# Half-side means combined a step later, two rows side by side in the coefficient store, and read-backs ahead for the last image

## The chip, the cores and the metric

The program runs on one core of one Trainium2 chip. The metric is the device time of one execution in microseconds (us). The core has five engines that run their own instruction lists side by side and meet through semaphores: TensorE (PE, with weight loads shown apart as PEld), VectorE (DVE), ScalarE (ACT), GpSimd (POOL) and SyncE (SP), which here issues every DMA. Matmul results land in PSUM (8 banks of 128 x 512 fp32); everything else on the chip lies in SBUF (128 partitions).

## The reference

Four images of 64 channels, 256 x 256 fp32. A first layer convolves each channel with its own separable filter and adds a bias times the image; a second layer takes a 2D Haar transform, weights it, mixes the channels, soft-thresholds, sums two such branches, transforms back and adds its input:

```python
k = einsum('ijk,imk->ijmk', hx, hy)           # per channel: an outer product of two 256-tap filters
x = irfft2(rfft2(x, 512) * rfft2(k, 512)/512)[..., :256, :256] + x * bias
f1 = haar2d(x)                                # f1: 4 x 64 x 256 x 256
for i in range(2):
    f4 = einsum('bchw,oc->bohw', f1 * v[i], conv_w[i])
    acc = acc + sign(f4) * relu(abs(f4) - tau[i])
out = haar2d(acc, inverse=True) + x
```

The filters hx and hy come from two small sine networks, run once at the start.

## The kernel before, in words

**Units and items.** A *unit* is two channels of one half of an image's rows (128 x 2 x 256 elements); an image has 64 units, the first 32 of the upper half (h = 0), the next 32 of the lower (h = 1), and there are 256 in all. An *item* is four Haar rows of one half with all channels; there are 64 per image. `coef` holds one image's Haar rows: 256 Haar columns lie as 2 blocks of 128 partitions, and along the free side stand half, block, a group of two rows, the row in it and the channel: `coef[p, h, block, group, row, channel]`.

**The steps.** One loop over 349 steps runs on every engine, each with its own list of what it does in a step, written out by hand; `schedule()` says which unit or item stands at which step. With end(b) = 64 + 69 b, image b's units go forward in steps end-63 to end, its items in end-26 to end+4 (h = 0), end+5, end+6 (the coarsest rows) and end+7 to end+37 (h = 1), and its units go back in steps end+9 to end+72 (32 of each half). The next image's forward half begins at end+6, so a step mostly has a forward unit of one image and an inverse unit of the one before. The last image's inverse steps 280 to 343 have no forward unit beside them.

**A forward unit u:** PE `conv_rows` (lines 360, 361), ACT `take_rows`, PE `conv_cols` (370, 372), DVE `take_conv` (560: adds the bias term and frees the PSUM bank, for which the next `conv_cols` waits), SP `keep_conv` (295: the result goes to `conv_dram`, to be read back at the end), ACT/POOL/DVE split it into three bf16 parts (461, 652, 465, 580), PE `haar_rows` (383), ACT `take_coef` (471), which writes `coef`.

**An item k:** PE `haar_cols` (397, 398; the weights are 128 columns of `coef`, the two rows of a group with their 64 channels), ACT `take_spec` (478, 479), PE `mix_channels` (410, which waits until `scale` of the item before has freed its two banks), DVE `scale` (568), ACT `sign_and_size` (484, 485), POOL `diff` (659), DVE `soft` (575), POOL `add_branches` (666), which writes `coef`.

**An inverse unit v:** ACT `turn` (495) gathers two channels of all rows from `coef` into `turned`, PE `inv_cols` (419), ACT `cols_to_high` (501), DVE `cols_to_low` (584), PE `inv_rows` (427), DVE `take_done` (591), which adds the read-back, and SP `store` (304). The read-back (`load_resid`, 300) goes into `done`, a ring of 7 slots; it is issued four steps ahead and waits until the store out of its slot has landed.

**Between the halves.** The Haar transform across the two 128-column sides of a row is left over. For the rows of partition 0, `load_edge` (285) brings a quarter image of them (15 or 16 KB, two DMAs) to `edge`, DVE `combine_edge` (606, 607) takes sum and difference, `return_edge` (291) brings them back (two DMAs). There are four per image, n = 0 to 3, loaded at end-9, end+6, end+24 and end+39. n = 0 and n = 2 are combined and returned one step after their load, n = 1 and n = 3 in the step of their load, at the end of DVE's step. DVE `couple` (598 to 601) joins the coarsest rows of the two halves twice per image, at end+3 and, with `couple_sides` (615 to 618), at end+8; the second waits for the return of n = 1. `turn` waits for the second `couple` (h = 0) and for the return of n = 3 (h = 1).

**What sets the order around the change.** In a DVE step: the second `couple`, `cols_to_low`, the first `couple`, `soft`, `scale`, `take_done`, `take_conv`, `split_low`, `combine_edge`. In an ACT step: `cols_to_high`, `split_high`, `take_coef`, `turn` (of the next step), `sign_and_size`, `take_spec`, `take_rows`, `split_mid`. In an SP step: toeplitz loads, image loads, `keep_conv`, `store`, `load_resid`, `load_edge`, `return_edge`. An instruction that waits holds up everything behind it on its own engine.

## Time and profile before

| | us |
|---|---|
| runs of the kernel before (3) | 1973.07, 1974.91, 1975.95 |
| median | 1974.91 |
| the profiled execution, whole | 1972.54 |
| its span, first to last instruction | 1970.7 |
| PE busy in the span | 1820.7 (92%) |
| DVE, ACT, POOL busy | 1548.3, 1563.3, 1273.6 |

The profile is of one execution. A timeline row gives the start, the duration, the engine, the line of the kernel and what it writes and reads; in brackets stands how long the engine had been idle before it and what ended that. A row with x8 is eight instructions merged. A row of the waits gives the sum of one such wait over the span, how often it came and the longest. A row of the lines groups all instructions of one line.

### The profile page before, as it was taken

The page shows a single profiled execution, that of the slowest core. Times are in us where ns is not written, and L with a number is a line of the kernel's source. Part 1 is how long each engine was busy: PE and PEld are TensorE (multiplying, and loading weights), DVE is VectorE, ACT ScalarE, POOL GpSimd, SP SyncE. Part 2 cuts the span into 40 slices and gives each one's busy share as a digit, 9 for nine tenths or more (in the row PEclk, how much of TensorE's full clock was granted, in tenths as well). Part 3 has the DMA queues.
Part 4 walks back from the last instruction along what each step waited for, and adds up shares of the span by engine and source line. Part 5 has one row for each costly group of instructions (what it writes and reads, how often), then busy time and mean ns, then how long its engine had stood idle before and what let it go on. Part 6 is the DMA issues. An engine that isn't in the chain of part 4 may idle for free.

```text
span 1970.7 us, 45485 instructions
## 1 busy us (share of the span) xinstructions
PE 1820.7 (92%) x16912; PEld 1687.7 (86%) x16912; DVE 1548.3 (79%) x1886; ACT 1563.3 (79%) x2564; POOL 1273.6 (65%) x772
## 2 busy tenths in 40 slices
PE   5999998899989999799999999889998999968875
PEld 4889997899989999699988999789998999957764
DVE  3435667798868888798976888989985888979974
ACT  2657777799968888699987888779996888869975
POOL 1336888789845556698973566678983556667720
PEclk9999998999999999899999999999999999989989
DMA  6998774577788988377788888567778899614357
GB/s 200 272 273 232 221 222 141 161 224 225 228 258 257 252 249 249 111 218 231 228 263 233 248 250 259 159 185 227 223 229 261 252 250 253 194 56 129 121 178 228
DMA packets 291512, 426.18 MB, mean 216 GB/s; under 512 B 25888, under 2 KB 159584, under 8 KB 291296
## 3 DMA queue, kind: packets, MB, share of 16 engines
q1 hardware_dynamic: 291296, 423.27, 72.2%
q8 instruction: 139, 2.28, 0.5%
q14 instruction: 77, 0.63, 0.1%
HBM read 287.67 MB, written 134.48 MB: 214 GB/s over the span
## 4 chain that ended last, share of the span: by engine, by line
PE 73%; DVE 8%; DMA 8%; issue 4%; ACT 4%; POOL 1%; SPq 1%; ACTq 0%; DVEq 0%
PE ps L410 11%; PE ps L361 10%; PE ps L370 10%; PE ps L419 9%; PE ps L383 7%; PE ps L397 7%; PE ps L360 5%; PE ps L372 5%; PE ps L398 5%; PE ps L427 4%; DMA out<-done 3%; DMA toep_y<-taps_dram 2%; DVE mixed L568 2%; DVE mixed L575 2%; DVE cols L584 1%
## 5 line engine op out<-in xcount | busy, mean ns | idle before, releaser
L659 POOL TENSOR_TENSOR mixed<-mixed,t_sb 128x1024 f32<-128x1024 f32 x256 | 498.1, 1946 | 301.2 <-ACT mixed L485 298.8
L652 POOL TENSOR_TENSOR rest<-conv,parts 128x512 f32<-128x512 f32 x256 | 419.8, 1640 | 296.6 <-ACT parts L461 275.0
L575 DVE SCALAR_TENSOR_TENSOR mixed<-mixed,signs 128x1024 f32<-128x1024 f32 x256 | 448.9, 1753 | 5.8 <-POOL mixed L659 5.6
L560 DVE SCALAR_TENSOR_TENSOR conv<-img,bias_sb,ps 128x256 f32<-128x256 f32 x512 | 222.7, 476 | 236.0 <-PE ps L372 225.0
L666 POOL TENSOR_TENSOR coef<-mixed 128x512 f32<-128x512 f32 x256 | 370.6, 1448 | 15.8 <-DVE mixed L575 15.8
L410 PE MATMUL ps<-mix,spec 64*128 64x128 f32 x4096 | 304.8, 289 | 58.8 <-DVE mixed L568 50.7
L361 PE MATMUL ps<-toep_x,img 128*128 128x128 f32 x2048 | 339.5, 279 | 9.1 <-DMA toep_x<-taps_dram 6.0
L495 ACT COPY turned<-coef 128x512 f32<-128x512 f32 x256 | 288.5, 1127 | 57.9 <-issue 32.3
L410 PEld LDWEIGHTS ps<-mix,spec 64*128 64x128 f32 x4096 | 256.2, 191 | 90.6 <-issue 38.2
L568 DVE TENSOR_TENSOR mixed<-ps,v_sb 128x1024 f32<-128x1024 f32 x256 | 310.0, 1211 | 5.3 <-PE ps L410 5.3
L370 PE MATMUL ps<-toep_y,rows 128*128 128x256 f32 x1024 | 308.0, 382 | 6.0 <-DMA toep_y<-taps_dram 5.7
L419 PE MATMUL ps<-inv_half,turned 128*128 128x128 f32 x2048 | 278.7, 280 | 17.4 <-DVE cols L584 14.3
L361 PEld LDWEIGHTS ps<-toep_x,img 128*128 128x128 f32 x2048 | 284.3, 195 | 11.4 <-issue 11.0
L419 PEld LDWEIGHTS ps<-inv_half,turned 128*128 128x128 f32 x2048 | 262.1, 197 | 26.0 <-issue 14.7
L484 ACT ACTIVATE signs<-mixed 128x1024 bf16<-128x1024 f32 x256 | 273.2, 1067 | 6.4 <-DVE mixed L568 6.3
L580 DVE TENSOR_TENSOR parts<-rest,parts 128x512 bf16<-128x512 f32 x256 | 253.7, 991 | 22.3 <-ACT parts L465 21.6
L485 ACT ACTIVATE mixed<-mixed 128x1024 f32<-128x1024 f32 x256 | 268.7, 1049 | 0.0
L501 ACT CAST cols<-ps 128x512 fp32r<-128x512 f32 x256 | 151.7, 593 | 137.4 <-PE ps L419 136.7
L461 ACT CAST parts<-conv 128x512 bf16<-128x512 f32 x256 | 158.8, 620 | 106.3 <-DVE conv L560 83.6
L397 PE MATMUL ps<-fwd,coef 128*128 128x130 f32 x1024 | 230.9, 308 | 10.2 <-DVE coef L601 10.2
L591 DVE TENSOR_TENSOR done<-ps,done 128x512 f32<-128x512 f32 x256 | 175.7, 686 | 71.4 <-PE ps L427 46.9
L372 PEld LDWEIGHTS ps<-toep_y,rows 128*128 128x128 f32 x1024 | 194.9, 190 | 26.9
(43 smaller groups left out, 2819.9 us busy)
## 6 DMA issues: line engine op xcount, KB each, us to landing
toep_y<-taps_dram SPq DMA_DIRECT2D x256, 256.0 KB, 4.7
conv_dram<-conv SPq DMA_DIRECT2D x256, 256.0 KB, 5.4
img<-in_x SPq DMA_DIRECT2D x128, 512.0 KB, 5.6
done<-conv_dram SPq DMA_DIRECT2D x256, 256.0 KB, 4.7
out<-done SPq DMA_DIRECT2D x256, 256.0 KB, 4.6
img<-in_x SPq DMA_DIRECT2D x128, 256.0 KB, 4.2
toep_x<-taps_dram SPq DMA_DIRECT2D x128, 256.0 KB, 4.2
toep_x<-taps_dram SPq DMA_DIRECT2D x128, 128.0 KB, 3.6
```

The source lines that it names most:

```text
L361: last = mm(o, img[:, first + h, c, w], near[:, c, :], start=h == 0, stop=True, skip_group_check=True)
L370: mm(ps[:, B_CONV, o:o + SIDE], rows[:, u % 2, c, 0, :], toep_y[:, u % 2, c, ::-1], start=True, stop=False, skip_group_check=True)
L372: last = mm(ps[:, B_CONV, o + P:o + SIDE], rows[:, u % 2, c, 1, :], toep_y[:, u % 2, c, SIDE - 1:P - 1:-1], start=False, stop=True, skip_g ...
L397: mm(ps[:, spec_bank(k), o:o + EDGE], two_rows[0], fwd[:, 0, :], start=True, stop=False, skip_group_check=True)
L410: last = mm(v[:, gp, :, g, qb, :], spec[r, k % 2, g, qb * P:(qb + 1) * P], mix[r, :], start=True, stop=True)
L419: last = mm(ps[:, cols_bank(v), (c * NBLK + m) * P:(c * NBLK + m + 1) * P], turned[:, v % 2, c, m, :], inv_half[:, m, :], start=True, stop ...
L495: nc.scalar.copy(turned[:, v % 2, :, :, :].rearrange("p c b n -> p (b n) c"), coef[:, h, :, :, :, 2 * cp:2 * cp + 2].rearrange("p b g a c ...
L568: V.tensor_tensor(mixed[:, k % 3, :].rearrange("p (m g c) -> p g m c", g=2, c=CH), ps[:, B_MIX:B_MIX + 2, :].rearrange("p g (m c) -> p g m ...
L575: V.scalar_tensor_tensor(mixed[:, k % 3, :], mixed[:, k % 3, :], 0.0, signs[:, k % 2, :], ALU.max, ALU.mult).then_inc(soft_ready, 1)
L652: G.tensor_tensor(rest[:, :], conv[:, u % 2, :, :].rearrange("p c w -> p (c w)"), parts[:, u % 2, 0, :], ALU.subtract).then_inc(rest_ready, 1)
L659: G.tensor_tensor(v, v, t_sb[:, h * ITEMS + q, :].unsqueeze(2).to_broadcast([P, 16, CH]), ALU.subtract).then_inc(diff_ready, 1)
L666: G.tensor_tensor(coef[:, h, :, 2 * q:2 * q + 2, :, :].rearrange("p b g a c -> p g b (a c)"), v[:, 0], v[:, 1], ALU.add).then_inc(threshol ...
```

## The change

Five edits.

1. `combine_edge` and `return_edge` of n = 1 and n = 3 go one step later (`edge_schedule`), and on DVE every `combine_edge` stands ahead of `take_done` and no longer at the end of the step.
2. The second `couple`, with `couple_sides`, goes on DVE from the head of its step to behind `scale`.
3. `turn` goes on ACT to the end of its step.
4. In `coef` the two rows of a group become the innermost axis: `coef[p, h, block, group, channel, row]`. An item's column weights are then two groups with 64 channels of one row, read at every second element; `turn` and `take_coef` go channel by channel and write or read the row pair side by side; `add_branches` writes at every second element. The host's tables are permuted to fit.
5. The last image (LAST = 192 on) has 14 spare slots for read-backs beside the ring, in buffers of the forward half that are then free (`img`, `toep_x`, `toep_y`, `conv`, `rows`); its read-backs are issued 4 to 17 steps ahead.

```diff
+def result_slots():
+    uses, place = [0] * (RING + SPARE), {}
+    for v in range(N_UNITS):
+        n = (v - LAST) % (RING + SPARE)
+        slot = v % RING if v < LAST else (LAST + n) % RING if n < RING else n
+        place[v] = slot, uses[slot]
+        uses[slot] += 1
+    return place, uses
+def lead(v):
+    return 4 if v < LAST else 4 + min(SPARE - 1, (v - LAST) // 2)
...
-            turn_at[last_item + 2 if n % 2 else last_item + 3] = (b, n)
+            turn_at[last_item + 3] = (b, n)
...
-        coef = sb("coef", [P, 2, NBLK, 2 * ITEMS, 2, CH])
+        coef = sb("coef", [P, 2, NBLK, 2 * ITEMS, CH, 2])
...
             def load_resid(v):
+                slot, uses = result_place[v]
                 sp.wait_ge(kept[v % 2], 16 * (v // 2 + 1))
-                after(sp, stored[v % RING], 16 * (v // RING))
+                after(sp, stored[slot], 16 * uses)
+                if slot >= RING and uses == 0:
+                    sp.wait_ge(coef_ready, N_UNITS)
+                    for k in range(2):
+                        sp.wait_ge(kept[k], 8 * N_UNITS)
...
-                if step + 4 in inv_at:
-                    load_resid(inv_at[step + 4])
+                for v in [inv_at[step + k] for k in range(4, 4 + SPARE) if step + k in inv_at]:
+                    if inv_at.get(step + lead(v)) == v:
+                        load_resid(v)
...
-                    two_rows = [coef[:, h, m, 2 * q + g, :, :].rearrange("p a c -> p (a c)") for m in range(NBLK)]
+                    four = [coef[:, h, m, 2 * q:2 * q + 2, :, g].rearrange("p g c -> p (g c)") for m in range(NBLK)]
...
-                nc.scalar.copy(turned[:, v % 2, :, :, :].rearrange("p c b n -> p (b n) c"),
-                               coef[:, h, :, :, :, 2 * cp:2 * cp + 2].rearrange("p b g a c -> p (b g a) c")).then_inc(turned_ready, 1)
+                nc.scalar.copy(turned[:, v % 2, :, :, :].rearrange("p c b (g r) -> p c (b g) r", r=2),
+                               coef[:, h, :, :, 2 * cp:2 * cp + 2, :].rearrange("p b g c r -> p c (b g) r")).then_inc(turned_ready, 1)
...
-                if step + 1 in inv_at:
-                    turn(inv_at[step + 1])
                 if step in item_at:
                     sign_and_size(item_at[step])
...
+                if step + 1 in inv_at:
+                    turn(inv_at[step + 1])
...
-                G.tensor_tensor(coef[:, h, :, 2 * q:2 * q + 2, :, :].rearrange("p b g a c -> p g b (a c)"), v[:, 0], v[:, 1],
+                G.tensor_tensor(coef[:, h, :, 2 * q:2 * q + 2, :, :].rearrange("p b g c r -> p r b (g c)"), v[:, 0], v[:, 1],
```

DVE's order around n = 1 of the second image (steps 139 to 141), before. `edge<-edge` is `combine_edge`, `edge<-coef` with 128x128 opens `couple`, `conv<-img` is `take_conv`.

```order
L568 TENSOR_TENSOR mixed<-ps,v_sb 128x2x8x64
L560 SCALAR_TENSOR_TENSOR conv<-img,bias_sb,ps 128x256 x2
L606 TENSOR_TENSOR edge<-edge 30x128
L607 TENSOR_TENSOR edge<-edge 30x128
L575 SCALAR_TENSOR_TENSOR mixed<-mixed,signs 128x1024
L568 TENSOR_TENSOR mixed<-ps,v_sb 128x2x8x64
L560 SCALAR_TENSOR_TENSOR conv<-img,bias_sb,ps 128x256 x2
L580 TENSOR_TENSOR parts<-rest,parts 128x512
L598 TENSOR_TENSOR edge<-coef 128x128
```

The same place on DVE after:

```order
L600 TENSOR_TENSOR mixed<-ps,v_sb 128x2x8x64
L592 SCALAR_TENSOR_TENSOR conv<-img,bias_sb,ps 128x256 x2
L607 SCALAR_TENSOR_TENSOR mixed<-mixed,signs 128x1024
L600 TENSOR_TENSOR mixed<-ps,v_sb 128x2x8x64
L639 TENSOR_TENSOR edge<-edge 30x128
L640 TENSOR_TENSOR edge<-edge 30x128
L592 SCALAR_TENSOR_TENSOR conv<-img,bias_sb,ps 128x256 x2
L612 TENSOR_TENSOR parts<-rest,parts 128x512
L607 SCALAR_TENSOR_TENSOR mixed<-mixed,signs 128x1024
L600 TENSOR_TENSOR mixed<-ps,v_sb 128x2x8x64
L631 TENSOR_TENSOR edge<-coef 128x128
```

One `soft` and one `scale` now stand ahead of the combine, and one pair more ahead of `couple`; one `take_conv` is still behind each of the two.

SP's queue around n = 3 of the first image (steps 103 and 104), before. `edge<-coef` is the load, `coef<-edge` the return.

```order
L300 DMA done<-conv_dram 128x512
L285 DMA edge<-coef 30x1x128 x2
L291 DMA coef<-edge 1x30x128 x2
L261 DMA toep_x<-taps_dram 128x2x256
L266 DMA toep_y<-taps_dram 128x2x256
L245 DMA img<-in_x 128x1024
L295 DMA conv_dram<-conv 128x512
L304 DMA out<-done 128x512
L300 DMA done<-conv_dram 128x512
```

The same place in SP's queue after:

```order
L331 DMA done<-conv_dram 128x512
L311 DMA edge<-coef 30x1x128 x2
L287 DMA toep_x<-taps_dram 128x2x256
L292 DMA toep_y<-taps_dram 128x2x256
L271 DMA img<-in_x 128x1024
L321 DMA conv_dram<-conv 128x512
L335 DMA out<-done 128x512
L331 DMA done<-conv_dram 128x512
L317 DMA coef<-edge 1x30x128 x2
```

The return has gone behind six other DMAs of the next step, two of which (`img` and `conv_dram`) wait for that step's `take_conv`, which on DVE stands behind the combine.

SP's queue at the end, last image, before: stores and read-backs take turns in both, but after the read-backs run out earlier, and only stores are left.

```order
L300 DMA done<-conv_dram 128x512
L304 DMA out<-done 128x512
L300 DMA done<-conv_dram 128x512
L304 DMA out<-done 128x512 x6
```

The end of SP's queue after:

```order
L331 DMA rows<-conv_dram 128x512
L335 DMA out<-done 128x512
L331 DMA done<-conv_dram 128x512
L335 DMA out<-done 128x512 x4
L335 DMA out<-img 128x512 x6
L335 DMA out<-toep_x 128x512 x2
L335 DMA out<-toep_y 128x512 x2
L335 DMA out<-conv 128x512 x2
L335 DMA out<-rows 128x512 x2
L335 DMA out<-done 128x512
```

What moved: the last read-back is issued 13 steps earlier, so that the last 19 stores have none between them; before it was the last 6.

## Rows read from the trace of the kernel before

**Rows 1.** Busy time by stretch: window, length, engines' busy us (x instructions), clock, DMA share, GB/s

```profile
590.00:740.00 150.00, 150.00 (x1441) 141.28 (x1440) 127.74 (x144) 125.09 (x206) 86.81 (x60) 1.00 0.90 253
1780.00:1875.00 95.00, 80.18 (x756) 71.90 (x754) 94.14 (x93) 88.39 (x137) 72.02 (x45) 1.00 0.39 125
1902.00:1922.00 20.00, 19.95 (x134) 17.65 (x133) 17.00 (x27) 20.00 (x28) 0.00 (x0) 1.00 0.77 232
1925.00:1958.00 33.00, 22.69 (x142) 18.93 (x142) 18.01 (x28) 21.97 (x28) 0.00 (x0) 1.00 0.79 225
```

**Rows 2.** Waits over the whole span: sum in us, times, longest

```profile
DVE edge L606 <- DMA edge<-coef: 49.3, 12, 7.6
DVE done L591 <- DMA done<-conv_dram: 19.6, 15, 2.4
```

**Rows 3.** Timeline, first image, steps 103 to 105, around n = 3

```profile
566.43 1.78 SPq L285 DMA_DIRECT2D edge<-coef  x2
...
571.81 0.28 DVE L606 TENSOR_TENSOR edge<-edge 30x128 f32<-30x128 f32 x1 [7.50 <-DMA edge<-coef]
572.32 1.66 SPq L291 DMA_DIRECT2D coef<-edge  x2
573.42 0.85 DVE L560 SCALAR_TENSOR_TENSOR conv<-img,bias_sb,ps 128x256 f32<-128x256 f32 x2
...
575.55 1.09 ACT L495 COPY turned<-coef 128x512 f32<-128x512 f32 x1 [9.96 <-issue]
580.84 1.06 PE L419 MATMUL ps<-inv_half,turned 128*128 128x128 f32 x8
```

**Rows 4.** Timeline, second image, steps 139 to 142, around n = 1

```profile
824.40 0.28 DVE L606 TENSOR_TENSOR edge<-edge 30x128 f32<-30x128 f32 x1 [6.49 <-DMA edge<-coef]
827.30 2.08 PE L410 MATMUL ps<-mix,spec 64*128 64x128 f32 x16 [5.91 <-DVE mixed L568]
828.47 0.27 DVE L598 TENSOR_TENSOR edge<-coef 128x128 f32<-128x128 f32 x1
831.74 1.20 DVE L575 SCALAR_TENSOR_TENSOR mixed<-mixed,signs 128x1024 f32<-128x1024 f32 x1
839.62 1.06 PE L419 MATMUL ps<-inv_half,turned 128*128 128x128 f32 x8
```

**Rows 5.** Timeline, last image, steps 279 and 280, the second couple

```profile
1752.30 0.29 DVE L598 TENSOR_TENSOR edge<-coef 128x128 f32<-128x128 f32 x1 [1.96 <-POOL coef L666]
1754.85 1.10 ACT L495 COPY turned<-coef 128x512 f32<-128x512 f32 x1 [5.10 <-DVE coef L618]
```

**Rows 6.** Lines: shapes, count, busy us, mean ns of one, idle before and releasers

```profile
L495 ACT COPY turned<-coef 128x512 f32<-128x512 f32 x256 | 288.5, 1127 | 57.9 <-issue 32.3 <-DVE coef L618 14.9 <-DMA coef<-edge 10.7
L471 ACT COPY coef<-ps 128x512 f32<-128x512 f32 x256 | 155.6, 608 | 0.3 <-PE ps L383 0.3
L666 POOL TENSOR_TENSOR coef<-mixed 128x512 f32<-128x512 f32 x256 | 370.6, 1448 | 15.8 <-DVE mixed L575 15.8
L397 PEld LDWEIGHTS ps<-fwd,coef 128*128 128x128 f32 x1024 | 158.6, 195 | 41.8 <-DVE coef L601 11.0 <-issue 1.8
L575 DVE SCALAR_TENSOR_TENSOR mixed<-mixed,signs 128x1024 f32<-128x1024 f32 x256 | 448.9, 1753 | 5.8 <-POOL mixed L659 5.6
```

**Rows 7.** Timeline, last image's inverse units: two PE steps, the last units

```profile
1876.83 1.05 PE L419 MATMUL ps<-inv_half,turned 128*128 128x128 f32 x8
1878.19 1.05 PE L419 MATMUL ps<-inv_half,turned 128*128 128x128 f32 x8
...
1958.05 1.05 PE L419 MATMUL ps<-inv_half,turned 128*128 128x128 f32 x8
1962.26 1.19 PE L427 MATMUL ps<-cols,inv_blk 128*128 128x512 f32 x2 [0.54 <-DVE cols L584]
1966.31 0.69 DVE L591 TENSOR_TENSOR done<-ps,done 128x512 f32<-128x512 f32 x1 [2.36 <-DMA done<-conv_dram]
```

**Rows 8.** The chain that ended last, its end: start, us, what

```profile
1897.42 2.07 PE ps L419 x8
...
1919.63 4.35 DMA out<-done
```

More of the change, by code:

```diff
@@ L68, in cols_bank @@
 def cols_bank(v):
-    return B_ROWS if v >= N_UNITS - 2 * UNITS and v % 2 else B_COLS
+    return B_ROWS if v >= LAST and v % 2 else B_COLS
 def done_bank(v):
-    return B_CONV if v >= N_UNITS - 2 * UNITS and v % 2 else B_DONE
+    return B_CONV if v >= LAST and v % 2 else B_DONE
 def users(bank, n):
     return n if n and bank(n - 1) == bank(n) else n - 1
+def result_slots():
[8 more added lines that the diff above has]
+    return 4 if v < LAST else 4 + min(SPARE - 1, (v - LAST) // 2)
 def schedule():
@@ L225, in after, with result @@
                 eng.wait_ge(s, n)
+        spare = ([img[:, k, :, :] for k in range(6)] + [tile[:, k, :, :] for tile in (toep_x, toep_y, conv) for k in range(2)] +
+                 [rows[:, k, :, :, :].rearrange("p c m i -> p c (m i)") for k in range(2)])
+        assert len(spare) == SPARE
+        def result(v):
+            slot = result_place[v][0]
+            return done[:, slot, :, :] if slot < RING else spare[slot - RING]
         block = ctx.enter_context(nc.Block())
@@ L326, in _ @@
                     return_edge(*edge_back_at[step])
-            for s in range(RING):
-                sp.wait_ge(stored[s], 16 * len(range(s, N_UNITS, RING)))
+            for s in range(RING + SPARE):
+                sp.wait_ge(stored[s], 16 * result_uses[s])
         @block.tensor
@@ L588, in take_done @@
                 dve.wait_ge(done_psum, v + 1)
-                dve.wait_ge(resid_loaded[v % RING], 16 * (v // RING + 1))
-                result = done[:, v % RING, :, :].rearrange("p c w -> p (c w)")
-                V.tensor_tensor(result, ps[:, done_bank(v), :], result, ALU.add).then_inc(done_ready, 1)
-            coarse = [coef[:, h, :, 0, 0, :] for h in range(2)]
+                slot, uses = result_place[v]
+                dve.wait_ge(resid_loaded[slot], 16 * (uses + 1))
+                V.tensor_tensor(result(v), ps[:, done_bank(v), :].rearrange("p (c w) -> p c w", c=2), result(v),
+                                ALU.add).then_inc(done_ready, 1)
+            coarse = [coef[:, h, :, 0, :, 0] for h in range(2)]
             def couple(b, before, steps, ready):
@@ L608, in combine_edge @@
                                 ).then_inc(edge_ready, 1)
-            side = [coef[0:1, :, m, 0:2, :, :].rearrange("p h g a c -> p h (g a c)") for m in range(NBLK)]
+            side = [coef[0:1, :, m, 0:2, :, :].rearrange("p h g c r -> p h (g c r)") for m in range(NBLK)]
             def couple_sides(b):
@@ L620, in _ @@
             for step in range(STEPS):
-                for b in range(BATCH):
-                    if step == last_forward_step(b) + 8:
-                        dve.wait_ge(edge_back, 32 * (4 * b + 2))
-                        couple(b, lambda: dve.wait_ge(thresholded, b * 2 * ITEMS + ITEMS + 1), split_step, side_step)
-                        couple_sides(b)
                 if step - 1 in inv_at:
@@ L635, in _ @@
                     scale(item_at[step + 1])
+                for b in range(BATCH):
+                    if step == last_forward_step(b) + 8:
+                        dve.wait_ge(edge_back, 32 * (4 * b + 2))
+                        couple(b, lambda: dve.wait_ge(thresholded, b * 2 * ITEMS + ITEMS + 1), split_step, side_step)
+                        couple_sides(b)
+                if step in edge_turn_at:
+                    combine_edge(*edge_turn_at[step])
                 if step - 2 in inv_at:
@@ L641, in _ @@
                     split_low(fwd_at[step - 1])
-                if step in edge_turn_at:
-                    combine_edge(*edge_turn_at[step])
         @block.gpsimd
```

24 lines of the change are left out of this document (13 added, 11 removed).

## The prediction

> **What bounds the kernel now.** I read the busy time by stretch first, since a share over the whole span mixes stages. In a stretch with forward and inverse units side by side PE is busy 150.00 of 150 us: there it is the bound, and what DVE (127.74), ACT (125.09) or POOL (86.81) save or lose by a few tenths a step costs nothing. While the last image's items run without forward units, DVE is busy 94.14 of 95. Behind them, with inverse units alone, ACT is busy 20.00 of 20 for a while, and then nobody is: PE 22.69 of 33 [rows 1]. So the edits can only pay at the seams between these stages and in the last image. The waits come next: DVE's combine waited 49.3 us for the edge load in 12 of 16 cases [rows 2]. At the seams I read the timeline, and for the end the chain of waits.
>
> **The wait at n = 3 (steps 103 to 105 and twice more).** SP begins the load at 566.43, it has landed at 571.81, after DVE idled 7.50; the return is issued at 572.32, ACT's copy for the lower half starts at 575.55 (3.2 us after that issue, with 9.96 of idle), and its column inverse stands on PE at 580.84 [rows 3]. After the change the load isn't issued or landed sooner, and one step is hardly longer than what it takes to land, so DVE still arrives early and waits until 571.8. What goes: `cols_to_low` of that step, and on ACT `take_rows`, are ahead of the wait, so PE gets a `conv_cols` further. What comes: `take_done` and `take_conv` (0.85) are still behind the combine, about 1.5 us, and the return is now queued behind an image load and a `keep_conv` that wait for this `take_conv`, and behind a store and a read-back. Two issues of SP took 1.66 together [rows 3], so four cost up to 3.3; since most of their time is not serial here I take 1.6. The return is then issued at 571.8 + 0.5 + 1.5 + 1.6 = 575.4, the copy starts at 578.6 and lasts 0.6, and the column inverse stands at 579.2 in place of 580.84: 1.6 gained. Ends: with no issue cost and the whole DMA hidden it would be the 7.5 of idle; with 3.3 of issue cost nothing. I take 1.6, three times: -4.8.
>
> **The wait at n = 1 (steps 139 to 142 and twice more).** The load lands at 824.40 after 6.49 of idle on DVE; `soft` and `scale` stood behind it, so PE's mix waited 5.91 until 827.30; `couple` ran from 828.47 to 831.8 (where `soft` begins at 831.74), and PE's first column inverse stood at 839.62 [rows 4]. After: `soft` and `scale` pass ahead of the combine and the mix waits no more, but `take_conv` of the next step is behind it, done at 824.4 + 0.5 + 0.85 = 825.8. The return, behind this `take_conv` and two to three issues (1.2), goes out at 827.0 and is there at 830.2. The couple, by then at the head of DVE's queue, runs from 830.2 to 833.5; the next `take_conv` (0.85) follows at 834.4, PE's `conv_cols` (about 0.9, as the eight matmuls of rows 3) at 835.3, and the column inverse stands there: 4.3 earlier than 839.62. DVE then has one `soft` (1.20 alone) less done than before; PE's next mix waits for it, and I give back 1.2. So 3.1, three times: -9.3, with ends of 0 (the wait only moves to `take_conv`) and 5.9.
>
> **The last image's start.** The same order without forward units: the couple waits 1.96 for POOL at 1752.30 with `soft` and `scale` behind it, and ACT's copy waits 5.10 for it with an item's sign and size behind [rows 5]. After, these go ahead. The couple itself comes about 1 us later, since its return does. Of the 5.1 I take 4.0; ends 0 and 5.1.
>
> **n = 0 and n = 2.** These combines stood at the end of the step and mostly didn't wait (12 waits of 16 in all, the long ones those of n = 1 and n = 3). Now they come some 2 us earlier in DVE's list and will wait about that long ahead of `take_conv`. In the PE-bound stretch DVE idles 22 of 150 us [rows 1], some 1 us a step, which hides the half. I take +0.4 for each of the 7 or 8: +3. Ends 0 and +8.
>
> **Two rows side by side.** `turn` takes 1127 ns for 512 elements, `take_coef` 608 for as many [rows 6]; the first writes successive elements 1 KB apart, the second writes pairs. After, `turn` writes in sequence and reads pairs: I take 0.6, with ends of 0.59 and 1.13 if the paired read was what cost. The Trainium skill's page SBUF — State Buffer, section "Door 1: The DMA port swizzle", says that SBUF wants two accesses to each 16-byte line for full rate, and by it the old write pays and the new one doesn't; no run shows it yet. ACT isn't the bound except at the end, so this counts only there. `add_branches` (1448 mean, much of it contention with DVE) and the weight loads of an item (195) [rows 6] get a step of two elements; no row shows such a step, and I take no change (rivals below).
>
> **The last image's items.** 27 steps are bound by DVE. `soft` takes 1753 on average [rows 6] and 1.20 when POOL is idle [rows 4]. With `turn` behind sign and size, POOL's `diff` starts up to 1.1 earlier and overlaps `soft` otherwise: between 0 and 27 x 0.55 = 15 gained. POOL is busy 72.02 of 95 and DVE's `soft` must meet it anyhow, so I take 3. The Trainium skill's page SBUF — State Buffer, section "Who interferes with whom", has GpSimd and a DVE operation with two SBUF inputs exclude each other. By that these 3 us would be nothing, as 23 times 1.20 and POOL's 72.02 already exceed the 95; that they exceed it also says that the exclusion isn't whole.
>
> **The end.** ACT-bound, 134 matmuls in 20 us at 10 a unit are 1.49 per unit; later 142 in 33 us are 2.32 [rows 1]. There the chain is nine links of "store landed, then the read-back into its slot" (4.35 for the first) [rows 8], and `take_done` waits 19.6 for read-backs [rows 2]. With spare slots this goes, and with `turn` at 0.6 ACT needs about 1.1 a unit; PE's own work is next, 1.36 a unit where nothing waits (1876.83 to 1878.19) [rows 7]. From the column inverse at 1897.42 [rows 8] to the last at 1958.05 [rows 7] are 31 units in 60.6; at 1.42 they take 44, 16.6 less. From 1958.05 to the end of the span, 1970.7, are 12.6; without the last read-back (`take_done` at 1966.31 waits 2.36) it is 1.05 + 0.6 + 0.7 + 1.19 + 0.7 + a landing of 4.35, with gaps some 9.2: 3.4 less. SP: about 33 stores and 14 read-backs of 0.262 MB are left at the start, 12.3 MB, and at 253 GB/s [rows 1] 49 us, just the 44 + 9 there are; so DMA takes the place of the wait if it slows. I take -20; ends -12 (225 GB/s, copy unchanged) and -23.
>
> **Sum.** -4.8 - 9.3 - 4.0 + 3 - 3 - 20 = -38.1. From the profiled execution, 1972.5, that is 1934.4; the median of the runs is 2.4 above that execution, so 1937.
>
> **Rivals.**
> - *The waits only move.* `take_conv` stands behind the combine and behind the couple as before, and the return gets later; then the seams give nothing: 1937 + 18 = 1955. For it: the load lands no sooner. Against: `soft`, `scale` and `take_rows` do pass. Chance 0.15.
> - *The end is bound by DMA or the copy stays at 1.1 us:* the end gives 12, 1945. For it: 0.79 of the DMA engines' time at 225 GB/s [rows 1]. Chance 0.18.
> - *POOL's write at every second element is slower.* At half as much again on 1.27 or so of its own, 0.6 an item; the first image's lone forward steps (some 27, where POOL is nearly full) and the last image's 27 lose 0.3 each: +17, 1954. Chance 0.10.
> - *Slower than before: weights at a step of two load slower.* One place: PE, the eight loads of an item in the PE-bound steps, some 220 items. Eight matmuls take up to 1.05 [rows 7]; if loads at double time set their pace, that is +1.05 an item, 231 us, about 2168; with half of it 2050. It decides from 38 / 220 = 0.17 an item, 22 ns a load. For it: PE has no slack there, and no row shows a stepped load. Against: eight bytes are two elements. The Trainium skill's page SBUF — State Buffer, section "Door 1: The DMA port swizzle", by its rule on lines leaves two elements to a line at this step and so speaks against it. Chance 0.07.
> - *The copy late in the step frees `soft` of POOL:* 11 more, 1926. Chance 0.13.
> - The forecast: 0.37.
>
> **Range and chances.** 1915 to 1958 takes in all but the slow weights and the ends of several terms at once. A change under 0.2% (4 us) could not be told from none here. Faster: all cases but the weights and a tenth part of the others' mishaps, 0.90; same 0.02; slower 0.08.
>
> **What the profile after would show.** `turn` near 600 ns, `add_branches` and the weight loads as before; the combine's waits still some 5 us at n = 1 and n = 3 and new ones of 2 at n = 0 and 2; PE's mix not waiting at n = 1; the copy's wait at n = 3 still near 10; inverse units at the end 1.4 apart, with no wait of `take_done` for a read-back. The forecast is wrong if weight loads pass 220 ns, or the units at the end stay over 1.6 apart.

## The result, and the profile after

The changed kernel takes 1960.60 us (median of 5 runs, 1957.86 to 1963.61), the kernel before 1973.07 in the same series (1969.11 to 1975.95): a ratio of 0.9938, 95% interval 0.9920 to 0.9955. It is 12.5 us faster; the forecast's sum was 38.1. The profiled execution has a span of 1961.8 against 1970.7.

The step numbers are the same in both kernels, so the two traces can be cut at the end of PE's last matmul in a step and each stretch compared. Below, after minus before in us. The n = 1 and n = 3 seams are steps 70 to 73 and 102 to 106 of the first image and their like; "first couple" is steps 64 to 70, 135 to 136, 204 to 205, 273 to 274; the last image's items 274 to 308; the end from 312.

```
stretch            forecast   measured   by image
n = 1 seams           -9.3       -2.8     -0.1  -2.0  -0.7
n = 3 seams           -4.8      +13.8     +5.2  +3.0  +4.6  (last image, steps 308 to 312, +1.0)
first couples          0        -10.5     -2.2  -2.6  -3.6  -2.0
last image            -7         -1.7     start -1.6, items -3.2, n = 2 at step 298 +3.1
the end              -20        -17.9
all other steps       +3 (n = 0, 2)  +10.2
sum                  -38.1       -8.9
```

So the gain at the end came, and the seams gave no gain: n = 1 and n = 3 together lose 11.0. Two things that the forecast did not hold, one gain (the first couples) and one loss (the other steps) of 10 us each, nearly cancel; that is luck.

In the kernel before, PE waited at n = 3 too, but for another reason. DVE's `cols_to_low` stood behind the combine, and PE's column inverse of the step waited 4.98 for it:

```profile
573.04 2.00 PE L419 MATMUL ps<-inv_half,turned 128*128 128x128 f32 x8 [4.98 <-DVE cols L584]
```

The inverse at 580.84 in [rows 3] is the next step's, and PE did not idle ahead of it. The change takes this wait away and puts another in its place. Timeline of the kernel after at n = 3 (start, us, engine, line, operation, idle before and what ended it), the counterpart of [rows 3]:

```profile
569.12 1.77 SPq L311 DMA_DIRECT2D edge<-coef  x2
...
574.07 0.28 DVE L639 TENSOR_TENSOR edge<-edge 30x128 f32<-30x128 f32 x1 [6.93 <-DMA edge<-coef]
575.08 0.85 DVE L592 SCALAR_TENSOR_TENSOR conv<-img,bias_sb,ps 128x256 f32<-128x256 f32 x2
575.95 0.35 SPq L271 DMA_DIRECT2D img<-in_x  x1
577.36 0.41 SPq L331 DMA_DIRECT2D done<-conv_dram  x1
577.81 1.80 SPq L317 DMA_DIRECT2D coef<-edge  x2
582.80 0.62 ACT L527 COPY turned<-coef 128x512 f32<-128x512 f32 x1 [12.97 <-issue]
583.33 0.58 ACT L533 CAST cols<-ps 128x512 fp32r<-128x512 f32 x1
583.94 0.69 DVE L616 TENSOR_TENSOR cols<-ps,cols 128x512 fp32r<-128x512 f32 x1 [7.41 <-ACT cols L533]
584.77 2.04 PE L451 MATMUL ps<-inv_half,turned 128*128 128x128 f32 x8 [7.16 <-DVE cols L616]
```

At step 102 this kernel is 1.13 behind the one before; the load (L311) is 2.69 later than in [rows 3], so 1.6 later in its own step. Of that, 1.0 is already in the store of that step (566.70 for 564.61), which stands on SP behind an image load that waits for `take_conv`; the rest is the read-back ahead of the load, which waits until the store out of its ring slot, issued at 560.58, has landed after 8.06. The return (L317) then goes out 3.3 behind the end of the combine (574.27 + 0.27): SP first waits for `take_conv` (575.08) and issues an image load, a keep, a store and a read-back. The turned copy starts 5.0 after that issue, not 3.2: the second half of the return lands at 582.73, and the copy starts at 582.80. And behind the copy ACT still holds `cols_to_high` of the step before (583.33), and DVE its `cols_to_low`: only then is the one column bank free, and PE's column inverse comes at 584.77. By then PE has idled 7.16, and it does the eight matmuls in 2.04 in place of the 1.06 of [rows 3]. The kernel before paid this as well, one step earlier, behind its 4.98; but there it was over after 3.6 us, here after more than 5.

Busy time by stretch (length; PE, PEld, DVE, ACT, POOL busy, instructions; granted clock, DMA share, GB/s), the counterpart of [rows 1]:

```profile
584.50:590.00 5.50, 5.22 (x37) 4.88 (x37) 2.89 (x6) 4.10 (x9) 2.27 (x2) 0.52 0.50 170
590.00:740.00 150.00, 150.00 (x1425) 141.46 (x1426) 100.35 (x140) 113.78 (x198) 96.66 (x58) 1.00 0.82 240
1911.00:1931.00 20.00, 19.71 (x132) 17.17 (x131) 16.68 (x26) 15.20 (x27) 0.00 (x0) 1.00 0.86 285
1931.00:1957.00 26.00, 25.53 (x172) 22.15 (x170) 21.98 (x36) 18.85 (x34) 0.00 (x0) 1.00 0.63 227
```

Behind the n = 3 wait the granted clock is 0.52 of full speed, near the lower of the two levels (1.2 of 2.4 GHz); in the kernel before it was 0.52 from 573.04 to 576.60. In the PE-bound stretch PE is as full as before, while DVE fell from 127.74 to 100.35. At the end ACT is no longer full (15.20 of 20), PE nearly.

At n = 1 (the counterpart of [rows 4], at a point where the kernel is 4.46 behind) the mix no longer waits. The return goes out 2.6 behind the start of the combine, as forecast, and the couple waits for it, as forecast. But PE waits too, 2.83 for `take_conv`, and its eight `conv_cols` matmuls then take until 841.79, 2.7 in place of the 0.9 reckoned (the last two rows are a step later):

```profile
828.67 0.28 DVE L639 TENSOR_TENSOR edge<-edge 30x128 f32<-30x128 f32 x1 [3.75 <-DMA edge<-coef]
831.31 1.71 SPq L317 DMA_DIRECT2D coef<-edge  x2
834.95 0.98 DVE L631 TENSOR_TENSOR edge<-coef 128x128 f32<-128x128 f32 x1 [2.14 <-DMA coef<-edge]
839.10 1.19 PE L402 MATMUL ps<-toep_y,rows 128*128 128x256 f32 x2 [2.83 <-DVE conv L592]
841.79 1.31 PE L451 MATMUL ps<-inv_half,turned 128*128 128x128 f32 x8
...
846.73 0.60 PE L402 MATMUL ps<-toep_y,rows 128*128 128x256 f32 x2
848.04 1.06 PE L451 MATMUL ps<-inv_half,turned 128*128 128x128 f32 x8
```

The waits over the whole span (sum, times, longest), beside [rows 2]: the combine waits longer than before, the couple anew, and `take_done` for no read-back any more.

```profile
DVE edge L639 <- DMA edge<-coef: 62.0, 15, 7.6
DVE edge L631 <- DMA coef<-edge: 9.6, 4, 3.8
DVE done L623 <- PE ps L459: 120.1, 77, 2.3
```

Lines (busy us, mean ns), beside [rows 6]: the turned copy is at 661 ns; 0.6 us was forecast.

```profile
L527 ACT COPY turned<-coef 128x512 f32<-128x512 f32 x256 | 169.2, 661 | 67.6 <-issue 39.3 <-DVE coef L651 17.2 <-DMA coef<-edge 11.1
L699 POOL TENSOR_TENSOR coef<-mixed 128x512 f32<-128x512 f32 x256 | 341.9, 1335 | 3.5 <-DVE mixed L607 3.5
L607 DVE SCALAR_TENSOR_TENSOR mixed<-mixed,signs 128x1024 f32<-128x1024 f32 x256 | 424.2, 1657 | 4.0 <-POOL mixed L692 3.8
```

### The profile page after: what moved, and what is told of

Read it like the earlier page. It is cut to its first block, busy times and chain, and to the rows that moved or that the text cites. A ratio compares the mean times of both kernels' runs of the same rounds, so it can differ in the third digit from the quotient of the medians.

```text
span 1961.8 us, 45506 instructions
## 1 busy us (share of the span) xinstructions
PE 1828.5 (93%) x16912; PEld 1694.6 (86%) x16912; DVE 1494.9 (76%) x1886; ACT 1475.3 (75%) x2564; POOL 1259.7 (64%) x772
## 4 chain that ended last, share of the span: by engine, by line
PE 70%; DVE 12%; issue 7%; DMA 7%; ACT 2%; SPq 1%; POOL 1%; DVEq 0%; ACTq 0%; POOLq 0%
PE ps L442 11%; PE ps L402 9%; PE ps L451 9%; PE ps L393 9%; PE ps L429 7%; PE ps L415 7%; PE ps L392 5%; PE ps L404 5%; PE ps L430 5%; PE ps L459 5%; DMA toep_y<-taps_dram 3%; DVE mixed L600 3%; DVE mixed L607 2%; DVE cols L616 2%; DVE conv L592 1%
## 5 line engine op out<-in xcount | busy, mean ns | idle before, releaser
L685 POOL TENSOR_TENSOR rest<-conv,parts 128x512 f32<-128x512 f32 x256 | 404.9, 1582 | 475.9 <-ACT parts L493 441.7
L692 POOL TENSOR_TENSOR mixed<-mixed,t_sb 128x1024 f32<-128x1024 f32 x256 | 524.4, 2048 | 156.3 <-ACT mixed L517 154.5
L607 DVE SCALAR_TENSOR_TENSOR mixed<-mixed,signs 128x1024 f32<-128x1024 f32 x256 | 424.2, 1657 | 4.0 <-POOL mixed L692 3.8
L699 POOL TENSOR_TENSOR coef<-mixed 128x512 f32<-128x512 f32 x256 | 341.9, 1335 | 3.5 <-DVE mixed L607 3.5
L402 PE MATMUL ps<-toep_y,rows 128*128 128x256 f32 x1024 | 311.4, 386 | 19.9 <-DVE conv L592 13.8
L612 DVE TENSOR_TENSOR parts<-rest,parts 128x512 bf16<-128x512 f32 x256 | 235.1, 919 | 6.0 <-ACT parts L497 5.9
L429 PE MATMUL ps<-fwd,coef 128*128 128x130 f32 x1024 | 234.9, 312 | 3.8 <-DVE coef L634 3.7
L623 DVE TENSOR_TENSOR done<-ps,done 128x512 f32<-128x512 f32 x214 | 145.6, 680 | 120.1 <-PE ps L459 120.1
L527 ACT COPY turned<-coef 128x512 f32<-128x512 f32 x256 | 169.2, 661 | 67.6 <-issue 39.3
```

The costliest lines, as they stand in the source:

```text
L402: mm(ps[:, B_CONV, o:o + SIDE], rows[:, u % 2, c, 0, :], toep_y[:, u % 2, c, ::-1], start=True, stop=False, skip_group_check=True)
L429: mm(ps[:, spec_bank(k), o:o + EDGE], four[0], fwd[:, 0, :], start=True, stop=False, skip_group_check=True)
L607: V.scalar_tensor_tensor(mixed[:, k % 3, :], mixed[:, k % 3, :], 0.0, signs[:, k % 2, :], ALU.max, ALU.mult).then_inc(soft_ready, 1)
L685: G.tensor_tensor(rest[:, :], conv[:, u % 2, :, :].rearrange("p c w -> p (c w)"), parts[:, u % 2, 0, :], ALU.subtract).then_inc(rest_ready, 1)
L692: G.tensor_tensor(v, v, t_sb[:, h * ITEMS + q, :].unsqueeze(2).to_broadcast([P, 16, CH]), ALU.subtract).then_inc(diff_ready, 1)
L699: G.tensor_tensor(coef[:, h, :, 2 * q:2 * q + 2, :, :].rearrange("p b g c r -> p r b (g c)"), v[:, 0], v[:, 1], ALU.add).then_inc(threshol ...
```

## The experiments

Theory A, before the first four runs: the later combine and return lose at n = 3 because the return stands behind `take_conv` and SP's other transfers, and the first couples' gain belongs to the layout. Theory B is in each run that the part tried does something else than A says. Theory C: the turned copy's late place is what loses at n = 3. Each run's text says what A, B and C give there. The runs of the kernel before in these three series have medians of 1975.2 to 1975.6, 2 us above the 1973.07 of the first series; medians are compared as they stand. The same cut as above, after each trace, kernel minus before:

```
kernel                      median   n=1    n=3   couple  last   end   other
changed kernel              1960.6   -2.8  +13.8  -10.5   -1.7  -17.9  +10.2
layout alone                1977.6   -1.0   +3.6   +0.3   -4.1   +1.0   +8.4
spare slots alone           1959.1   +1.4   +2.4   -0.5   -0.2  -18.5   +2.7
layout + spare slots        1960.2   -1.6   +3.6   +0.1   -3.9  -17.5  +11.5
changed, combine old step   1945.9   -1.5   +1.3  -13.7   -5.3  -17.9   +5.6
changed, turn early         1998.3  +12.9  +22.5   -2.4   +2.3  -17.9   +8.1
changed, return first       1939.2   -7.7   -7.2   -8.6   -1.7  -17.7  +13.2
old step, no layout         1935.5   -3.3   -0.3  -12.8   -4.1  -18.4   -2.1
spare slots + late turn     1944.2   +1.0   +1.2  -10.8   +0.6  -18.4   -0.5
return first, no layout     1930.0   -8.7   -3.3  -12.8   -0.2  -18.4   +0.5
the same, odd n only        1928.0   -7.2   -2.5   -9.1   -4.2  -17.8   +0.5
the same, layout, cols ahead 1935.4  -9.0   -3.4  -10.1   -5.5  -16.8   +7.6
```

Differences of medians decide; a trace is one execution and can stand 5 us from its kernel's median (1941.1 of 1945.9 in the fifth row). A row tells where, not how much to the last unit.

**The layout alone.**

```diff
-        coef = sb("coef", [P, 2, NBLK, 2 * ITEMS, 2, CH])
+        coef = sb("coef", [P, 2, NBLK, 2 * ITEMS, CH, 2])
```

> The kernel before with the two rows side by side alone; all orders and the store's slots as before. Theory A (the short copy in the first couple belongs to the layout; the stepped weights and POOL's write cost nothing; the end is held by the read-backs, so a faster turn brings nothing there): the couple's copy falls from 1.17 to 0.23 us, the first couples of the three seams give 3.4 + 4.4 + 2.8 = 10.6, so 1962 (1959 to 1965), and from step 312 to the end still about 71 us. Theory B (the copy got short because the moved order lets it meet POOL at another time): copy still near 1.2 us, time 1970 to 1974.

Measured: 1977.56 (1.0009, 0.9997 to 1.0021). The first couples' copy still takes 1.84 to 1.85 in images 2 to 4: theory A on the copy falls, in spite of the new step of two. And other steps lose 8.4, some 0.048 in each PE-bound step. The cause stands in PE's line for the weights of an item (minimum/median/maximum ns), of the kernel before and of the changed one:

```profile
L397 PEld LDWEIGHTS ps<-fwd,coef x1024: 186/189/338, 151.3 to 1872.4; 128*128 128x128 f32 x171
L397 PE MATMUL ps<-fwd,coef x1024: 274/275/585, 151.4 to 1872.5; 128*128 128x130 f32 x171
```

```profile
L429 PEld LDWEIGHTS ps<-fwd,coef x1024: 192/196/337, 152.3 to 1880.8; 128*128 128x128 f32 x171
L429 PE MATMUL ps<-fwd,coef x1024: 281/281/585, 152.4 to 1881.0; 128*128 128x130 f32 x171
```

A load at a step of two elements takes 196 in place of 189, a matmul 281 in place of 275. This line and its twin have eight of them in an item: 8 x 6 ns = 0.048, the loss per step. The mean of [rows 6], 195, holds stalls too, and it moved by less: 199 after.

**The spare slots alone.**

```diff
-                if step + 4 in inv_at:
-                    load_resid(inv_at[step + 4])
+                for v in [inv_at[step + k] for k in range(4, 4 + SPARE) if step + k in inv_at]:
+                    if inv_at.get(step + lead(v)) == v:
+                        load_resid(v)
```

> The kernel before with the spare slots and the read-backs ahead alone; turn stays at 1.13 us. Theory A (the gain at the end is the read-backs'): from step 312 to the end 54 to 57 us instead of 71.2, time 1956 to 1959 (-14 to -17). Theory B (it needs the turn at 0.66, since ACT is the bound of these steps at 1.49 a unit and above): the end gives 5 to 9 only, time 1964 to 1968.

Measured: 1959.07 (0.9910, 0.9892 to 0.9928), and the end gives 18.5, as much as in any kernel with the short copy. Theory A holds: the turn's speed is worth nothing there. One window of this kernel (columns as above):

```profile
1906.00:1936.00 30.00, 29.95 (x200) 26.64 (x199) 25.32 (x40) 29.69 (x40) 0.00 (x0) 0.99 0.89 297
```

20 units (two ACT instructions each) in 30 us with ACT full (29.69): 1.50 a unit. In the changed kernel ACT is not full and yet a unit takes 1.51. Its timeline at the end shows a round trip over two units:

```profile
1912.93 1.05 PE L451 MATMUL ps<-inv_half,turned 128*128 128x128 f32 x8
1914.02 0.59 ACT L533 CAST cols<-ps 128x512 fp32r<-128x512 f32 x1 [0.52 <-PE ps L451]
1914.64 0.69 DVE L616 TENSOR_TENSOR cols<-ps,cols 128x512 fp32r<-128x512 f32 x1 [0.37 <-ACT cols L533]
1915.39 0.74 PE L459 MATMUL ps<-cols,inv_blk 128*128 128x512 f32 x2
1915.97 1.05 PE L451 MATMUL ps<-inv_half,turned 128*128 128x128 f32 x8
```

Column inverse, ACT's copy, DVE's remainder, row inverse, and the next column inverse into the same bank: 1915.97 - 1912.93 = 3.04 for two units. So two limits seem to lie at nearly the same pace, and the short copy takes away only one. This is read from the rows; PE is busy 19.71 of 20 there, and the last run below, which breaks this round trip, does not get faster.

**Both, without any moved order.** Edit: the two diffs above together.

> The change without any of its moved orders: layout and spare slots alone. Theory A (the moves of combine, couple and turn lose more at n = 3 than they gain at n = 1 and at the last image's start): 1973 - 10.6 - 18 = 1944 (1941 to 1948), well under the changed kernel's 1960.6. Theory B (what was lost at n = 3 comes with the layout or the read-backs' bytes, not with the moves): 1957 to 1962, as the changed kernel.

Measured: 1960.19 (0.9919), as the changed kernel. By the numbers this is theory B's outcome, but not by its reason: the n = 3 seams lose 3.6 here, not 13.8. What A had wrong is where the first couples' 10 us come from (+0.1 here).

**The changed kernel with the combine in its old step.**

```diff
-            turn_at[last_item + 3] = (b, n)
+            turn_at[last_item + 2 if n % 2 else last_item + 3] = (b, n)
```

and `combine_edge` at the end of DVE's step again.

> The changed kernel with the combine and the return of the edges back in their old step and place (couple and turn stay late). Theory A (at n = 3 the loss is the return, which is issued 5.5 us later behind take_conv and six transfers of its step): the +12.5 us of the n = 3 seams are gone and n = 1 loses its 3 again or not, so 1945 to 1951. Theory C (the loss is the turn's late place, with the next column inverse's copy queued behind it): 1957 to 1962.

Measured: 1945.93 (0.9850, 0.9828 to 0.9873), 14.7 less than the changed kernel: the move of the combine and the return is a loss, and the late turn and couple are a gain of 14 over the run before. Theory C falls.

**The changed kernel with the turn early.**

```diff
                 if step - 3 in fwd_at:
                     take_coef(fwd_at[step - 3])
+                if step + 1 in inv_at:
+                    turn(inv_at[step + 1])
                 if step in item_at:
```

> The changed kernel with ACT's turn back in its early place, ahead of an item's sign and size (combine and return stay a step later). Theory A (the loss at n = 3 is the late return and not the turn's place): the n = 3 seams lose as much as in the changed kernel or more, since sign, take_rows and split_mid now wait behind the turn too, and the first couples meet POOL again (copy 1.1 to 1.9 us), so 1966 to 1976. Theory C (the turn's place is what lost there): 1948 to 1956.

Measured: 1998.34 (1.0116, 1.0095 to 1.0137), slower than the kernel before and beyond both ranges. With the return a step later an early turn that waits holds up the rest of ACT's step: +22.5 at n = 3 and +12.9 at n = 1, where in the second image ACT idles 6.91 ahead of it (4.18 in the changed kernel). The first couples' gain goes too (-2.4), their copy is at 1.85 again.

**The changed kernel with the return first.** `return_edge` at the head of SP's step, ahead of `load_x`; nothing else.

```diff
             for step in range(STEPS):
+                if step in edge_back_at:
+                    return_edge(*edge_back_at[step])
                 if step + 1 in fwd_at and fwd_at[step + 1] + 2 < N_UNITS:
```

> The changed kernel with the return of the edges issued at the head of SP's step, ahead of the toeplitz, image, keep and store transfers, and nothing else moved. Theory A1 (what is late at n = 3 is the return's place in SP's queue): it goes out 3 us sooner, at 0.5 us behind the combine, the n = 3 seams lose 1 to 2 us instead of 3 to 5, and n = 1 gains 2 more, so 1943 to 1951. Theory A2 (what is late is the combine itself, a step later behind the load): 1957 to 1961.

Measured: 1939.18 (0.9819, 0.9798 to 0.9839), 21 less than the changed kernel and better than A1 said. Timeline of this kernel at the same n = 3:

```profile
575.37 0.28 DVE L639 TENSOR_TENSOR edge<-edge 30x128 f32<-30x128 f32 x1 [7.28 <-DMA edge<-coef]
575.88 1.65 SPq L317 DMA_DIRECT2D coef<-edge  x2
579.10 0.62 ACT L527 COPY turned<-coef 128x512 f32<-128x512 f32 x1 [8.59 <-issue]
580.24 0.69 DVE L616 TENSOR_TENSOR cols<-ps,cols 128x512 fp32r<-128x512 f32 x1 [2.41 <-ACT cols L533]
581.08 1.13 PE L451 MATMUL ps<-inv_half,turned 128*128 128x128 f32 x8 [2.15 <-DVE cols L616]
```

The return goes out 0.5 behind the start of the combine and the copy starts 3.2 after it, as before the change. So the 5.0 came with the transfers ahead of it; over the 16 returns the two DMAs land 2.1 and 2.3 after their issue (medians), and 3.8 and 3.3 in the changed kernel. PE idles 2.15 and not 7.16, and its eight matmuls take 1.13. n = 3 now gives 7.2 and n = 1 7.7.

**Old step, without the layout.** Edit: the combine's old step as above, and the old order of `coef`; spare slots, late turn and late couple stay.

> Spare slots, late couple and late turn, with the old order of the two rows and the combine's old step: the 1945.9 us kernel less the layout. Theory A (the stepped weights cost 6 ns a load, 275 to 281 from matmul to matmul and 8 loads an item, 0.045 us in each PE-bound step, 8 to 11 us in all; the turn of 0.66 instead of 1.13 gives 3 in the last image and nothing at the end): 1938 (1934 to 1942). Theory B (with the turn at the end of ACT's step its length stands ahead of the next column copy, so the short turn is worth what the weights cost): 1945 to 1950.

Measured: 1935.46 (0.9802, 0.9781 to 0.9823), 10.5 less than with the layout: A. The line of the weights is at 189 and 275 again:

```profile
L429 PEld LDWEIGHTS ps<-fwd,coef x1024: 186/189/338, 151.8 to 1850.4; 128*128 128x128 f32 x171
L429 PE MATMUL ps<-fwd,coef x1024: 274/275/585, 151.8 to 1850.5; 128*128 128x130 f32 x171
```

**Spare slots and the late turn alone.** Edit: as the run before, with the couple at the head of DVE's step again.

> As the run before but with the couple in its old place at the head of DVE's step: spare slots and late turn alone. Theory A (the late turn shifts sign and size, so POOL's diff no longer starts just ahead of the first couple's copy, and that is the 10 us of the first couples and the last image's start): 1938 to 1944. Theory B (the late couple is what gave them): 1955 to 1960, no better than the spare slots alone (1959).

Measured: 1944.21 (0.9843, 0.9823 to 0.9862), 15 less than the spare slots alone: A, the late turn gives the first couples' 10.8, and 1944.21 is at the edge of A's range; the couple's own late place gives the 9 to the run before. The first couple of the second image, first in the kernel before, then in this one:

```profile
797.75 1.90 POOL L659 TENSOR_TENSOR mixed<-mixed,t_sb 128x1024 f32<-128x1024 f32 x1 [0.29 <-ACT mixed L485]
797.85 1.89 DVE L601 COPY coef<-edge 128x128 f32<-128x128 f32 x1
799.79 0.80 PE L397 MATMUL ps<-fwd,coef 128*128 128x130 f32 x2 [3.07 <-DVE coef L601]
802.54 1.91 PE L419 MATMUL ps<-inv_half,turned 128*128 128x128 f32 x8
```

```profile
799.08 1.27 POOL L699 TENSOR_TENSOR coef<-mixed 128x512 f32<-128x512 f32 x1
800.74 0.23 DVE L634 COPY coef<-edge 128x128 f32<-128x128 f32 x1
801.02 0.49 PE L429 MATMUL ps<-fwd,coef 128*128 128x130 f32 x2 [1.43 <-DVE coef L634]
801.57 2.29 POOL L692 TENSOR_TENSOR mixed<-mixed,t_sb 128x1024 f32<-128x1024 f32 x1 [1.22 <-ACT mixed L517]
802.49 1.05 PE L451 MATMUL ps<-inv_half,turned 128*128 128x128 f32 x8
```

Before, POOL's `diff` begins 0.10 ahead of the copy, and the copy (0.23 when alone) ends when `diff` ends: 797.75 + 1.90 = 799.65, 797.85 + 1.89 = 799.74. With `turn` late, the copy falls between two POOL operations. PE waits 1.43 and not 3.07, and its eight matmuls take 1.05 and not 1.91: the granted clock from 799.80 to 805.80 is 0.55 before and 1.00 here. So the 1.66 that the copy is shorter make this stretch 3.9 shorter. In images 2 to 4 the first couple's copy is at 1.84 to 1.89 in all five traces with an early turn (before, layout, spare slots, both, early turn) and at 0.23 in all eight with a late one. The second couple's copy went the other way in the six kernels with a late couple whose return is early again (the combine in its old step, or the return first): 1.81 to 1.82 in the first two or three images, 1.07 before. The Trainium skill, page "SBUF — State Buffer", section "Who interferes with whom", has a DVE copy in its two-port mode and GpSimd exclude each other for a whole instruction, whoever was first; the trace agrees, to 0.1 us.

**Return first, without the layout.** Edit: the changed kernel with the return first and the old order of `coef`.

> The changed kernel without the layout and with the return at the head of SP's step: are the two gains independent? Theory A (they are: the layout costs PE 10.5 us in the PE-bound steps, the return's place 6.7 against the old step): 1935.5 - 6.7 = 1929 (1926 to 1932). Theory B (at n = 3 the blocked copy is followed by the next column copy, and with a copy of 1.13 us this takes the return's gain back): 1933 to 1937.

Measured: 1930.04 (0.9786, 0.9759 to 0.9812): A, the two gains add up, to 1 us.

**The same, odd n only.**

```diff
+                if step in edge_turn_at and edge_turn_at[step][1] % 2:
+                    combine_edge(*edge_turn_at[step])
                 if step - 2 in inv_at:
                     take_done(inv_at[step - 2])
...
+                if step in edge_turn_at and edge_turn_at[step][1] % 2 == 0:
+                    combine_edge(*edge_turn_at[step])
```

and the return first for odd n alone.

> As the run before, but only the odd quarters (n = 1, 3) have their combine in the new place and their return ahead; n = 0 and 2 as in the kernel before. Theory A (the combines of n = 0 and 2, now ahead of take_done and take_conv, cost 3.1 at step 298 of the last image and up to 1 a piece before): 3 to 5 less than the run before, 1925 (1922 to 1928). Theory B (their waits are hidden in the PE-bound steps and step 298 is paid back at the end): as the run before, within 2.

Measured: 1927.96 (0.9767, 0.9742 to 0.9791), 2.1 less than the run before, by intervals that overlap: not settled. Step 298 does lose its loss (-0.5 in place of +4.3), but the first couples of the first and last image give 3.7 less. That is at the edge of A's range, and B's bound of 2 as well. And the loss at step 298 does not need the moved combine: the spare slots with the late turn have it too (+4.2 against the spare slots alone), with the combine in its old place. In the changed kernel and in that one `soft` overlaps POOL's `diff` there and takes 2.65 and 2.53, and PE waits 3.32 and 2.93 for the `scale` behind it; in the changed kernel with the combine in its old step `soft` takes 1.20, `diff` the longer 3.26, and PE waits 1.29. What tips it was not tried. It is the fastest median here, 47.6 under the kernel before in the same series.

**The same, with the layout and the column inverse ahead.**

```diff
+                if step >= 312 and step in inv_at:
+                    inv_cols(inv_at[step])
                 if step - 2 in inv_at:
                     inv_rows(inv_at[step - 2])
...
-                if step in inv_at:
+                if step < 312 and step in inv_at:
                     inv_cols(inv_at[step])
```

> As the run before, with the layout again, and from step 312 on PE issues the column inverse ahead of the row inverse of two units before. Theory A (at the end the pace of 1.51 a unit is the round trip column inverse, ACT's copy, DVE's remainder, row inverse, with two column banks; the row inverse's 0.45 leaves it): 1.36 a unit, from step 312 to the end 48 to 50 us instead of 53.3; in all 1925 + 10.5 - 4.5 = 1931. Theory B (the transfers set the pace: SP was at 0.86 share): still 52 to 54 us, 1935 to 1937.

Measured: 1935.40 (0.9801), from step 312 to the end 54.4, no gain (53.5 in the run before). The time is B's, A's pace of 1.36 did not come: it is 1.5 to 1.6 still. But the trace shows a new wait and not the transfers:

```profile
1892.65 0.71 PE L461 MATMUL ps<-cols,inv_blk 128*128 128x512 f32 x2
1893.45 0.58 ACT L537 CAST cols<-ps 128x512 fp32r<-128x512 f32 x1 [0.52 <-PE ps L461]
1893.94 0.66 ACT L531 COPY turned<-coef 128x512 f32<-128x512 f32 x1
1894.88 0.97 PEld L453 LDWEIGHTS ps<-inv_half,turned 128*128 128x128 f32 x8 [0.47 <-ACT turned L531]
```

Now ACT's copy waits for the row inverse (0.52), since `cols` has two slots, the turned copy stands behind it on ACT, and the next column inverse's weights wait 0.47 for that (27 such waits from 1885 to 1930, 10.4 us). One wait was traded for another. What the transfers allow beyond it stays open; a third slot was not tried.

## Why the prediction was wrong

The direction was right, the size not: 1937 forecast, 1960.6 measured, outside the range of 1915 to 1958. Neither of its own signs of being wrong came (weight loads past 220 ns, units over 1.6 apart): they watched the wrong places. The rival "the waits only move" (1955) had the right mechanism at the seams, `take_conv` behind the combine and a later return, but put them at nothing, not at a loss of 11.0. By its steps:

- **n = 3, the step that failed most (-4.8, measured +13.8).** The wait in SP's queue was sized rightly (3.1 behind the combine's end, measured 3.3). What failed is around it. "The load isn't issued or landed sooner" was taken as no later; it was issued 1.6 and landed 1.1 later in its step. The 3.2 from issue to copy was carried over; behind the other transfers it was 5.0. "The column inverse stands at 579.2", 0.6 behind the copy's start, left out that the copy, now last on ACT, has `cols_to_high` behind it, and that `cols_to_low` and the column bank hang on that: 2.0. And nothing was put down for the clock behind PE's new idle, about 1 on those eight matmuls alone; the sum set the new inverse against 580.84, by when the kernel before had its wait and its low clock behind it. With the return first, which takes away 2.8 of queue, the 1.8 of landing and the low clock, these seams give 7.2; the move was sound, its way back was not.
- **n = 1 (-9.3, measured -2.8).** In the second image the chain of waits came as forecast to 0.4; the eight matmuls behind PE's wait took 2.7 where 0.9 were reckoned, 1.8 against the 3.1 of gain. A step later they take 1.3 (846.73 to 848.04), so 0.4 was a price from the wrong row and 1.4 the clock. "Three times" failed as well: one image was read, and the three gave 0.1, 2.0 and 0.7. With the return first it is -7.7, most of the difference in the first image (-4.0 for -0.1), where PE then idles 2.27 and its eight matmuls take 1.4, not 2.7.
- **Last image's start (-4.0).** -1.6; with the return first the same -1.6, so this one isn't the return. The layout alone, with nothing moved, gives 1.4 in the same steps, and the late turn and couple without the layout give 1.2; so the gain isn't the moved orders' alone, and the two hardly add. What holds them was not tried.
- **n = 0 and n = 2 (+3).** Against the kernel with the old step +3.6 at one place, n = 2 of the last image (step 298), +0.3 at n = 2 of the first, nothing at the others. The sum lies near +3 by luck: no 0.4 for each came, and the one large loss came also with the combine in its old place (above).
- **Stepped weights (0, with a rival at 22 ns a load and 0.07).** 6 to 7 ns a load, and 10.5 us. "No row shows such a step, and I take no change" is a term put at nothing without a row. The rival's place and mechanism were right, and its own condition (PE has no slack there) made even 6 ns count; the text set it to all or nothing. The Trainium skill's page "SBUF — State Buffer", section "Door 1: The DMA port swizzle", asks for two accesses to a 16-byte line, and by it this step would cost nothing; the measured loads say otherwise, and they decide.
- **The turned copy (0.6).** 0.66, and worth nothing at the end, where the forecast counted on it.
- **POOL's write.** As forecast nothing: its median is 1278 ns before and 1277 after.
- **The last image's items (-3).** -3.2, eaten at step 298 (+3.1). The size is right; the cause isn't shown to be the turn's late place, as the layout alone, with the turn in its old place, gives 2.3 of it.
- **The end (-20).** -17.9: read-backs as forecast, but units at 1.51 and not 1.42. By the rows the round trip above sets the pace, not PE's own 1.36; no run shows it apart from other waits.
- **Not in the sum: the first couples (-10.5).** The rival of 1926 had the late copy keep out of POOL's way, but at `soft`; it was the couple's copy, at one place an image, with PE's clock behind it.

## What to carry to other kernels

When a step is moved, walk the way back to its end: what stands ahead of the answer in the DMA queue, what stands behind the instruction that waits for it, and how long PE idles meanwhile: here waits of 2.83, 3.07, 4.98 and 7.16 were each followed by matmuls at about half speed. Between PE-bound steps an operand's stride is read off the median of a line, not its mean: 6 ns a load, eight times an item, were as large as the seam that was being tuned. And before an engine's order is changed for its own sake, look whether two operations that exclude each other start within a tenth of a microsecond: a shift there can be worth more than the move, as it was in the first couples, or undo it.

## What was not expected of the hardware

- A weight load whose elements stand eight bytes apart: 196 ns in place of 189, and 281 in place of 275 for its matmul.
- A DVE copy of 0.23 us lasted 1.89 when POOL had begun 0.10 earlier, at either layout of its target.
- A wait on PE cost more than itself: behind 3.07 idle eight matmuls took 1.91, behind 1.43 1.05; behind 7.16 2.04, with a granted clock of 0.52 over the next 5.5 us. The length of the last idle doesn't settle it: with the return first, 2.15 at n = 3 of the first image was followed by a clock of 1.00, and 2.16 at n = 1 of the second by 0.50.
- Two small transfers needed 5.0 us from issue to use in place of 3.2 with four larger ones issued just ahead of them.
